# Attention values and sums in one TensorE pass, parted by DMA, with reordered scores and stack copies

## The chip, the cores and the metric

The kernel runs on one core of a Trainium2 chip. The metric is device time in microseconds (us), the median of three runs. The core has five engines that work in order, each on its own list, and meet at semaphores: TensorE (PE, with its weight loads shown as PEld), VectorE (DVE), ScalarE (ACT), GpSimd (POOL) and SyncE (SP, which only issues DMA).

## The reference, cut to what matters

Two decoder layers run over x of 8 sequences of 128 tokens by 128 features. Each has attention blocks and a mixture-of-experts block. The attention, with 16 heads of 8 features, comes in four kinds: a cross attention with rotary embedding (layer 0), a "long" and a "segment" self-attention that are fused, and a "given" attention with a mask (layer 1). All four compute, per sequence and head:

```python
scores = jnp.einsum('bhqd,bhkd->bhqk', q, k) / jnp.sqrt(jnp.asarray(dh, x.dtype))
if mask is not None:
    scores = jnp.where(mask[:, None, :, :], scores, jnp.asarray(-1000000000.0, x.dtype))
attn = jax.nn.softmax(scores, axis=-1)
out = jnp.einsum('bhqk,bhkd->bhqd', attn, v)
out = out.transpose(0, 2, 1, 3).reshape(b, s, d)
return out @ w_out.T + b_out
```

## The kernel before

The kernel has straight-line phases: recurrence and entry, `attention_b` (four cross pairs), the first expert loop, `attention_de` (four long and four segment pairs in turn, then four given pairs), and the second expert loop. A pair is two sequences; s = 0 or 1 names a sequence in it, and n = p.n + s is the running number of a unit, 32 units in all. 16 heads make two halves of 8, one PSUM tile `sc[half]` of 128x1024 each.

The order in every attention phase is written out by hand in one function `stage(r, p, q, ...)` for each engine, called once a stage. In a stage, r is the pair whose projections are made, p the pair whose scores and maxima are made, and q the pair that is finished (its second unit's transposed scores, its weighted values, its output projection); `late` is the segment pair whose fusion is still open, `ahead` and `last` are the two stages that run into the expert loop. Every engine walks its list in order, so what waits at a list's head stops all behind it.

A unit goes through these steps.

1. POOL splits queries and keys into stacks (`split_high`, `split_low`); PE transposes them (`stack_T`), ACT copies them to `qkT` (`stacks`, L639).
2. PE computes `scores` (L861) into `sc[0]`, then `sc[1]`; DVE takes the maxima (L1391, 1 for each half) and writes them into two spare rows of the query stack (L1398, L1400).
3. PE transposes the stack again (`stack_maxima`, L895), ACT copies it to `qmT` (`stacks_m`, L643).
4. PE computes the transposed scores with the maxima taken off (`scores_T`, L861), into the same `sc[half]`; ACT exponentiates into `probs` (L624).
5. PE makes the weighted values (`numerators`, L912, against `v_pad`) and, in a second pass over the same `probs`, the sums (`sums`, L919, against `ones_pad`): 16 f32 matmuls each with 32 columns of weights, two records each. The results AV and SUMS lie side by side in the PSUM bank `bk6`.
6. DVE takes the reciprocal of SUMS (L1406) and multiplies AV with it (L1412): `normalise`. PE then makes the output: `outputs` for cross and given pairs, `late_projections` for a long and its segment pair, whose fusion follows a stage later (`late_transposes`, `late_fusion`).

`scores` of a half must wait for the exponentials that last used that half (`u_exp`), and `scores_T` of half 0 for the maxima of the pair that follows (`u_max`). PE's list in a stage before the change runs: scores(p,0,0), scores_T(q,1,1), stack_T(p,1), normed(r), late_transposes, scores_T(q,1,0), scores(p,0,1), inputs(r,0), numerators(q,1), stack_maxima(p,0), sums(q,1), late_fusion, scores(p,1,0), scores_T(p,0,1), stack_T(r,0), scores_T(p,0,0), scores(p,1,1), inputs(r,1), late_projections or outputs(q), numerators(p,0), stack_maxima(p,1), sums(p,0). DVE's runs: maxima(p,0,0), normalise(q,0), maxima(p,0,1), rotate or counts, norm_stats, maxima(p,1,0), outputs(late), normalise(q,1), maxima(p,1,1), and the rest (inputs of segments or masks, rotate, short_rows, alone, norm_apply, outputs(q)). SP issues only loads here: contexts, masks and expert weights.

Of the kernel before, what the change touches and what calls it, by code (L numbers as in the profile page):

```python
# [49 lines left out]
H, HD = 16, 8  # L50
# [30 lines left out]
def program(nc, A, out):  # L81
    ctx = ExitStack()
    with ctx:
# [6 lines left out]
        def sem(name):  # L90
# [39 lines left out]
        mix_rep = sb("mix_rep", [128, B, D])  # L130
# [19 lines left out]
        p_lo = sb("p_lo", [128, 2, 2, 1024], F16)  # L150
        inv_sum = sb("inv_sum", [128, 2, S])
# [4 lines left out]
        lone = sb("lone", [128, 2, 2])  # L156
        lone_x = sb("lone_x", [128, 2, D])
# [57 lines left out]
        AV, SUMS = bk6[:, 0:128], bk6[:, 128:256]  # L215
        own = lambda a: a.rearrange("p (i c) -> p i c", c=40)[:, :, 0:HD]
# [23 lines left out]
        u_st, u_exp, u_vpad, u_av, u_rsum, u_norm = (  # L240
            sem("u_" + n) for n in ("st", "exp", "vpad", "av", "rsum", "norm"))
# [105 lines left out]
        def _(sp):  # L347
# [25 lines left out]

            with sp.Fori(1, E0ALL // DEPTH) as p:
# [13 lines left out]
            for e in range(2):  # L388
                sp.dma_start(w1[:, e, :], A["w1"][e]).then_inc(ld_w1[e], 16)
            for i in range(2, B // 2):  # L390
                sp.wait_ge(u_vpad, given(i - 2).n + 2)
                sp.wait_ge(e_any, 3 * (i - 2) + 1)
                load_pair(i)

# [14 lines left out]
        def _(pool):  # L409
# [27 lines left out]
            pool.memset(v_pad[:, :, :, :], 0.0)  # L437
            pool.memset(ones_pad[:, :], 0.0).then_inc(ready, 1)
            pool.wait_ge(ready, 3)
            pool.memset(own(ones_pad[:, :]), 1.0)  # L440
# [16 lines left out]
            def copy_values(p, s):  # L457
# [11 lines left out]
                pool.tensor_copy(v_pad[:, s, :, :].rearrange("p g (i c) -> p g i c", c=40)[:, :, :, 0:HD],  # L469
                                 v.rearrange("p (g i c) -> p g i c", g=G, c=HD)).then_inc(u_vpad, 1)  # L470
# [106 lines left out]
        def _(act):  # L577
# [59 lines left out]
            def stacks(n, s):  # L637
                act.wait_ge(u_stack_ps, n + 1)
                act.activation(qkT[:, s, :, :].rearrange("p a b -> p (a b)"), bk7h, ACT.Copy).then_inc(u_qkT, 1)  # L639
# [5 lines left out]

            def stage(r, p, q, nxt=None, late=None, ahead=None, last=None):
                if q:
                    exp(q.n + 1, 1)
                if r and r.kind in ("cross", "long"):
                    evac_xT(xnT[:, :], rows_of(r), (XT_B if r.kind == "cross" else XT_D) + r.i + 1)  # L650
                if q:
                    exp(q.n + 1, 0)
# [1245 lines left out]
```

## Time and profile before

| | |
|---|---|
| runs | 485.23 us median of 3 (483.99 to 487.8) |
| profiled execution | 485.42 us, its span 483.6 us |
| PE busy / PEld / DVE / ACT / POOL | 88% / 58% / 75% / 56% / 34% of the span |
| mean granted clock of PE | 0.965 |
| attention_b, about | 40 to 108 us of the span |
| attention_de, about | 200 to 385 us of the span |

The span runs from the first to the last instruction of the profiled execution; 1.8 us of its time lie outside. Busy shares are means over phases with different limits, so a stage is to be read by itself. A stage is counted here from the first maxima (L1391) of one pair to the first of the next. Of attention_de the stages are called by r: an L stage (r long, p segment), an S stage (r segment, p long), and given stages (p given).

### The profile page before, as it was taken

The page shows a single profiled execution, that of the slowest core. Times are in us where ns is not written, and L with a number is a line of the kernel's source. Part 1 is how long each engine was busy: PE and PEld are TensorE (multiplying, and loading weights), DVE is VectorE, ACT ScalarE, POOL GpSimd, SP SyncE. Part 2 cuts the span into 40 slices and gives each one's busy share as a digit, 9 for nine tenths or more (in the row PEclk, how much of TensorE's full clock was granted, in tenths as well). Part 3 has the DMA queues.
Part 4 walks back from the last instruction along what each step waited for, and adds up shares of the span by engine and source line. Part 5 has one row for each costly group of instructions (what it writes and reads, how often), then busy time and mean ns, then how long its engine had stood idle before and what let it go on. Part 6 is the DMA issues. An engine that isn't in the chain of part 4 may idle for free.

```text
span 483.6 us, 14168 instructions
## 1 busy us (share of the span) xinstructions
PE 427.8 (88%) x5669; PEld 279.1 (58%) x5669; DVE 361.4 (75%) x906; ACT 269.8 (56%) x399; POOL 163.6 (34%) x297
## 2 busy tenths in 40 slices
PE   8997888898679999878887987789989999999996
PEld 3554665665346666446565655545554556777775
DVE  3766477678898888657868688467666785999995
ACT  2513555552746777266656666335455577777763
POOL 6113323302458877442424324122334011211110
PEclk9899699899999999979999999699999999999999
DMA  8000000000011141000000000000000001121101
GB/s 273 2 2 11 13 19 18 20 3 0 16 35 50 49 112 67 2 1 3 2 3 3 3 1 3 1 23 3 24 3 1 3 3 43 54 78 47 44 1 45
DMA packets 9082, 13.10 MB, mean 27 GB/s; under 512 B 1466, under 2 KB 7490, under 8 KB 9026
## 3 DMA queue, kind: packets, MB, share of 16 engines
q1 hardware_dynamic: 8884, 12.25, 8.3%
q8 instruction: 41, 0.67, 0.6%
q14 instruction: 13, 0.11, 0.1%
q10 hardware_dynamic: 144, 0.07, 0.1%
HBM read 11.79 MB, written 0.52 MB: 25 GB/s over the span
## 4 chain that ended last, share of the span: by engine, by line
PE 61%; DVE 26%; ACT 4%; issue 4%; POOL 3%; DMA 1%; DVEq 0%; POOLq 0%; ACTq 0%
DVE smax L1391 10%; PE bk L919 5%; PE sc L861 4%; PE bk L912 3%; PE bk L1242 3%; PE bk L1232 3%; PE bk L1234 3%; DVE inv_sum L1406 3%; PE sc L1092 3%; PE sc L1094 3%; PE sc L1093 3%; PE bk L895 2%; PE bk L963 2%; DVE gated L1733 2%; PE bk L786 2%
## 5 line engine op out<-in xcount | busy, mean ns | idle before, releaser
L1391 DVE TENSOR_REDUCE smax<-sc 128x8 f32<-128x1024 f32 x64 | 78.1, 1220 | 60.2 <-PE sc L861 60.2
L624 ACT ACTIVATE probs<-sc 128x1024 f32<-128x1024 f32 x64 | 65.2, 1025 | 58.8 <-PE sc L861 58.6
L1721 DVE SCALAR_TENSOR_TENSOR x_all<-bk,comb,x_all 128x128 f32<-128x128 f32 x192 | 53.7, 342 | 1.4 <-PE bk L1242 1.3
L545 POOL TENSOR_TENSOR gated_lo<-gated,gated_hi 128x512 f16<-128x512 f32 x36 | 41.7, 1160 | 27.7 <-ACT gated_hi L705 26.4
L740 ACT ACTIVATE probs<-sc,w 128x512 f32<-128x512 f32 x64 | 40.8, 686 | 15.5 <-PE sc L1094 15.4
L912 PE MATMUL bk<-probs,v_pad 128*32 128x128 f32 x1024 | 37.1, 289 | 4.2 <-issue 2.9
L1799 DVE TENSOR_TENSOR p_lo<-probs,p_hi 128x1024 f16<-128x1024 f32 x32 | 38.4, 1223 | 2.9 <-ACT p_hi L747 2.4
L452 POOL TENSOR_TENSOR w_lo<-w,w_hi 128x1024 f16<-128x1024 f32 x8 | 18.0, 2250 | 60.1 <-ACT w_hi L620 60.1
L861 PE MATMUL sc<-qmT,qkT 32*128 32x128 f16 x512 | 26.1, 221 | 13.4 <-DVE smax L1391 12.7
L643 ACT ACTIVATE qmT<-bk 128x512 f16<-128x512 f16 x32 | 19.1, 597 | 32.9 <-PE bk L895 32.9
L919 PE MATMUL bk<-probs,ones_pad 128*32 128x128 f32 x1024 | 37.1, 289 | 0.0
L639 ACT ACTIVATE qkT<-bk 128x1024 f16<-128x1024 f16 x32 | 32.6, 1020 | 7.9 <-PE bk L840 7.9
L705 ACT ACTIVATE gated_hi<-gated 128x512 f16<-128x512 f32 x36 | 22.6, 630 | 25.0 <-DVE gated L1733 24.9
L1191 PE MATMUL bk<-w_hi,gated_hi 128*128 128x128 f16 x144 | 26.0, 219 | 9.8 <-issue 3.8
L912 PEld LDWEIGHTS bk<-probs,v_pad 128*32 128x32 f32 x1024 | 28.0, 115 | 10.9 <-issue 9.3
L1406 DVE RECIPROCAL inv_sum<-bk 128x128 f32<-128x128 f32 x32 | 30.4, 949 | 1.8 <-PE bk L919 1.8
L489 POOL CAST q_stack<-qkv 128x256 f16<-128x256 f32 x16 | 6.4, 402 | 72.4 <-PE bk L895 32.1
L919 PEld LDWEIGHTS bk<-probs,ones_pad 128*32 128x32 f32 x1024 | 28.1, 116 | 3.9 <-issue 1.0
L1232 PE MATMUL bk<-w_hi,p_hi 128*128 128x128 f16 x256 | 30.3, 219 | 0.0
L1234 PE MATMUL bk<-w_lo,p_hi 128*128 128x128 f16 x256 | 30.3, 219 | 0.0
L861 PEld LDWEIGHTS sc<-qmT,qkT 32*128 32x128 f16 x512 | 15.4, 94 | 25.2 <-issue 24.2
L861 PE MATMUL sc<-qkT 24*128 24x128 f16 (+1 forms) x512 | 26.3, 221 | 0.6 <-ACT probs L624 0.6
(256 smaller groups left out, 1070.5 us busy)
## 6 DMA issues: line engine op xcount, KB each, us to landing
w<-in_w SPq DMA_DIRECT2D x8, 514.0 KB, 4.0
w<-in_w SPq DMA_DIRECT2D x18, 192.0 KB, 2.3
wd<-in_wd SPq DMA_DIRECT2D x1, 644.0 KB
x_all<-in_x SPq DMA_DIRECT2D x2, 256.0 KB, 3.5
ctxT<-in_ctx_t SPq DMA_DIRECT2D x4, 128.0 KB, 2.9
ctx_tok<-in_ctx SPq DMA_DIRECT2D x4, 128.0 KB, 2.1
mask_in<-in_mask SPq DMA_DIRECT2D x4, 128.0 KB, 2.5
out<-x_all SPq DMA_DIRECT2D x1, 512.0 KB, 3.2
```

The lines of the kernel that those rows point to most:

```text
L545: pool.tensor_tensor(gated_lo[:, k % DEPTH, :], gated[:, k % DEPTH, :], gated_hi[:, k % DEPTH, :], ALU.subtract).then_inc(c_glo, 1)
L624: act.activation(probs[:, n % 2, half, :], sc[half][:, :], ACT.Exp, scale=HD ** -0.5).then_inc(u_exp, 1)
L740: act.activation(hid[:, k % 2, fc, :], (bank_a, bank_b, bank_c, bank_d)[fc], ACT.Gelu, bias=w1[:, k // 2, 1024 + fc:1025 + fc]).then_inc(f ...
L861: mm = pe.matmul(sc[half][:, jj * 512 + g * 128:jj * 512 + (g + 1) * 128], stationary(r, g), moving(r, g), start=not mask, stop=True, skip ...
L912: pe.matmul(AV[32 * g:32 * g + 32, :], v_pad[:, s, g, 32 * i:32 * i + 32], probs[:, s, i // 2, c], start=i == J - 1, stop=i == 0)
L919: mm = pe.matmul(SUMS[32 * g:32 * g + 32, :], ones_pad[:, 32 * i:32 * i + 32], probs[:, s, i // 2, c], start=i == J - 1, stop=i == 0)
L1232: pe.matmul(dst, hid_hi[:, h, fc, t], w1_hi[:, slot, c], start=b == 0 and fc == 0, stop=False, skip_group_check=True)
L1234: pe.matmul(dst, hid_hi[:, h, fc, t], w1_lo[:, slot, c], start=False, stop=False, skip_group_check=True)
L1391: dve.tensor_reduce(smax[:, s, 8 * half:8 * half + 8], sc[half][:, :].rearrange("p (h k) -> p h k", k=S), X, ALU.max).then_inc(u_max, 1)
L1406: dve.reciprocal(inv_sum[:, s, :], SUMS).then_inc(u_rsum, 1)
L1721: op = dve.scalar_tensor_tensor(x_all[:, bb, :], (bk4, bk5)[k % 2][:, b * 128:(b + 1) * 128], w, x_all[:, bb, :], ALU.mult, ALU.add)
L1799: dve.tensor_tensor(hid_lo[:, k % 2, fc, :], hid[:, k % 2, fc, :], hid_hi[:, k % 2, fc, :], ALU.subtract).then_inc(f_lo, 1)
```

## The change

- `numerators` and `sums` become one function `weigh`, called for each half: `v_pad` now holds, for each head, its 8 value columns interleaved with columns of ones, so that 16 f32 matmuls give values and sums in alternate rows of `bk6[:, 0:256]` (half 0 in the first 128 columns, half 1 in the others). `ones_pad` is gone.
- ACT copies that to `weighted_sb` (`weighted_out`); SP issues two DMAs for each unit from SBUF to SBUF (`move_weighted`) that put the even rows to `num_sum[:, s, 0]` and the odd ones to `num_sum[:, s, 1]`; `normalise` waits for both (`u_moved`) and reads SBUF. The output weights are permuted to the new order of rows on the host, and the given pairs' addition does it by its access pattern.
- PE: scores(r,0,0) moves from the head of the next stage to before the last `weigh`; scores(p,0,1) goes ahead of scores_T(q,1,0), scores(p,1,1) ahead of scores_T(p,0,0), scores(p,1,0) to right after stack_maxima(p,0). Outputs and late projections are made for each unit; the first comes before scores(p,1,1). late_transposes moves behind stack_T(r,0), late_fusion to the stage's end.
- ACT: stacks(r,0) goes between the two exponentials of (p,0); stacks(p,1) and the evacuation of the long output move up. `qkT` has three buffers (its space is shared with `mix_rep`).
- DVE: normalise(q,0) goes behind maxima(p,0,1) and rotate or counts, maxima(p,1,1) directly behind maxima(p,1,0), normalise(q,1) behind that and the inputs; short_rows and its buffers `lone`, `lone_x` (now two) move a stage later.
- SP: the 64 DMAs stand in its list in the order of the units; those of attention_b stand ahead of the reloads of the expert weights.

```diff
-        v_pad = sb("v_pad", [128, 2, G, 160])
-        ones_pad = sb("ones_pad", [128, 160])
-        qkT = sb("qkT", [128, 2, 8, S], F16)
+        v_pad = sb("v_pad", [128, 2, 2 * G, 96])
+        qkT = sb("qkT", [128, 3, 8, S], F16)
...
+            def move_weighted(n):
+                s = n % 2
+                sp.wait_ge(u_avs, n + 1)
+                if n >= 2:
+                    sp.wait_ge(u_norm, n - 1)
+                for half in range(2):
+                    sp.dma_start(num_sum[64 * half:64 * half + 64, s, :, :], weighted_sb[:, s, half, :])\
+                      .then_inc(u_moved[s], 16)
+            for n in range(UNITS_D):
+                move_weighted(n)
             with sp.Fori(1, E0ALL // DEPTH) as p:
...
+            def weighted_out(n, s):
+                act.wait_ge(u_av, n + 1)
+                if n >= 2:
+                    act.wait_ge(u_moved[s], 32 * (n // 2))
+                act.activation(weighted_sb[:, s, :, :], WEIGHTED.rearrange("p (h q) -> p h q", h=2), ACT.Copy)\
+                   .then_inc(u_avs, 1)
...
                 if q:
+                    weighted_out(q.n, 0)
                     exp(q.n + 1, 1)
+                if late:
+                    act.wait_ge(d_short_ps, late.i + 1)
+                    act.activation(longT[:, :, :].rearrange("p s t -> p (s t)"), bk4[:, 0:256], ACT.Identity,
...
+                if q:
+                    weighted_out(q.n + 1, 1)
+                if p:
+                    exp(p.n, 1)
...
+                if r and p:
+                    stacks(r.n, 0)
                 if p:
                     exp(p.n, 0)
...
+            def weigh(n, s, half, r):
+                if half == 1:
+                    pe.wait_ge(u_vpad, n + 1)
+                    if n >= 1:
+                        pe.wait_ge(u_avs, n)
+                    if r and r.kind == "cross":
+                        pe.wait_ge(v_sb, r.n + 2 - s)
+                pe.wait_ge(u_exp, 2 * n + 2 - half)
+                for jj in range(2):
                     for g in range(G):
+                        c = slice((jj * G + g) * 128, (jj * G + g + 1) * 128)
+                        mm = pe.matmul(WEIGHTED[32 * g:32 * g + 32, 128 * half:128 * half + 128],
+                                       v_pad[:, s, 2 * g + half, 32 * jj:32 * jj + 32], probs[:, s, half, c],
+                                       start=jj == 0, stop=jj == 1)
+                if half == 0:
+                    mm.then_inc(u_av, 1)
...
             def stage(r, p, q, nxt=None, late=None, ahead=None, last=None):
-                if p:
-                    scores(p, 0, 0)
...
-                if late:
-                    late_transposes(late)
+                if p:
+                    scores(p, 0, 1)
                 if q:
                     scores_T(q, 1, 0, p)
...
-                if p:
-                    scores(p, 0, 1)
...
                 if q:
-                    numerators(q.n + 1, 1, r)
+                    weigh(q.n + 1, 1, 1, r)
                 if p:
                     stack_maxima(p, 0, True)
+                    scores(p, 1, 0)
                 if q:
-                    sums(q.n + 1, 1)
-                if late:
-                    late_fusion(late)
+                    weigh(q.n + 1, 1, 0, r)
                 if p:
-                    scores(p, 1, 0)
                     scores_T(p, 0, 1, True)
...
+                if late:
+                    late_transposes(late)
+                if q and q.kind == "segment":
+                    late_projection(q, r, 0)
+                elif q and q.kind == "cross" and not last:
+                    output(q, 0)
                 if p:
+                    scores(p, 1, 1)
                     scores_T(p, 0, 0, True)
-                    scores(p, 1, 1)
...
+                if p:
+                    weigh(p.n, 0, 1, r)
+                    stack_maxima(p, 1, r)
+                if r:
+                    scores(r, 0, 0)
+                if p:
+                    weigh(p.n, 0, 0, r)
+                if late:
+                    late_fusion(late, r)
                 if q and q.kind == "segment":
-                    late_projections(q, r)
...
+                    late_projection(q, r, 1)
...
             def normalise(q, s):
                 n = q.n + s
-                dve.wait_ge(u_av, n + 1)
-                dve.reciprocal(inv_sum[:, s, :], SUMS).then_inc(u_rsum, 1)
+                dve.wait_ge(u_moved[s], 32 * (n // 2) + 32)
+                dve.reciprocal(inv_sum[:, s, :], num_sum[:, s, 1, :]).then_inc(u_rsum, 1)
...
                 if p:
                     maxima(p, 0, 0)
-                if q:
-                    normalise(q, 0)
...
+                if q:
+                    normalise(q, 0)
+                if late:
+                    short_rows(late)
...
                 if p:
                     maxima(p, 1, 0)
-                if late:
-                    outputs(late)
+                if p:
+                    maxima(p, 1, 1)
...
                 if q:
                     normalise(q, 1)
...
-                if p:
-                    maxima(p, 1, 1)
+                if late:
+                    outputs(late)
```

## Rows read from the trace of the kernel before

**Rows 1.** The page: busy shares of the engines; the chain by engine and line.

```profile
PE 427.8 (88%) x5669; PEld 279.1 (58%) x5669; DVE 361.4 (75%) x906; ACT 269.8 (56%) x399; POOL 163.6 (34%) x297
...
PE 61%; DVE 26%; ACT 4%; issue 4%; POOL 3%; DMA 1%; DVEq 0%; POOLq 0%; ACTq 0%
DVE smax L1391 10%; PE bk L919 5%; PE sc L861 4%; PE bk L912 3%; PE bk L1242 3%; PE bk L1232 3%; PE bk L1234 3%; DVE inv_sum L1406 3%; PE sc L1092 3%; PE sc L1094 3%; PE sc L1093 3%; PE bk L895 2%; PE bk L963 2%; DVE gated L1733 2%; PE bk L786 2%
```

**Rows 2.** Windows by stage: from:to, length, busy PE PEld DVE ACT POOL, clock, DMA.

```profile
73.36:88.47 15.11, 13.18 (x240) 9.23 (x240) 10.34 (x20) 8.47 (x12) 4.50 (x13) 1.00 0.06 16
257.66:270.72 13.06, 10.88 (x232) 7.61 (x230) 10.85 (x27) 8.23 (x11) 5.36 (x16) 1.00 0.01 3
270.72:285.06 14.34, 12.15 (x246) 8.92 (x247) 10.07 (x22) 8.56 (x13) 3.91 (x11) 1.00 0.01 3
298.11:316.99 18.88, 14.47 (x232) 10.10 (x233) 10.86 (x25) 7.40 (x9) 4.93 (x15) 0.73 0.01 2
...
58.32:103.00 44.68, 38.13 (x705) 27.01 (x705) 33.41 (x71) 24.07 (x33) 12.85 (x30) 0.96 0.06 16
218.55:298.11 79.56, 67.30 (x1406) 48.19 (x1407) 62.55 (x141) 50.12 (x68) 27.55 (x79) 1.00 0.01 3
316.99:378.00 61.01, 54.38 (x930) 31.69 (x931) 42.56 (x93) 30.20 (x35) 18.97 (x42) 1.00 0.04 11
```

**Rows 3.** Groups by line: busy us, mean ns of one, idle before and its releaser.

```profile
L1391 DVE TENSOR_REDUCE smax<-sc 128x8 f32<-128x1024 f32 x64 | 78.1, 1220 | 60.2 <-PE sc L861 60.2
L624 ACT ACTIVATE probs<-sc 128x1024 f32<-128x1024 f32 x64 | 65.2, 1025 | 58.8 <-PE sc L861 58.6
L919 PE MATMUL bk<-probs,ones_pad 128*32 128x128 f32 x1024 | 37.1, 289 | 0.0
L1406 DVE RECIPROCAL inv_sum<-bk 128x128 f32<-128x128 f32 x32 | 30.4, 949 | 1.8 <-PE bk L919 1.8
L1412 DVE TENSOR_TENSOR aoT<-bk,inv_sum 128x128 f32<-128x128 f32 x32 | 9.3, 292 | 2.3 <-DVE inv_sum L1406 0.5
L657 ACT ACTIVATE shortT<-bk 128x256 f32<-128x256 f32 x4 | 1.5, 378 | 0.0
```

**Rows 4.** The chain inside one S stage: start, length, what.

```profile
258.88 0.88 DVE inv_sum L1406
...
259.84 0.29 DVE aoT L1412
...
262.22 1.01 PE bk L919 x32
263.23 0.35 PE sc L861 x14
```

**Rows 5.** The chain inside one cross stage.

```profile
79.34 1.01 PE bk L919 x32
...
87.09 1.01 PE bk L919 x32
```

**Rows 6.** DMA issues: KB each and us to landing; below, SP's issue times.

```profile
ctx_tok<-in_ctx SPq DMA_DIRECT2D x4, 128.0 KB, 2.1
mask_in<-in_mask SPq DMA_DIRECT2D x4, 128.0 KB, 2.5
...
w<-in_w SPq DMA_DIRECT2D x8, 514.0 KB, 4.0
...
L383 SPq DMA_DIRECT2D ctx_tok<-in_ctx x4: 328/333/432, 176.8 to 339.7; - x4
```

**Rows 7.** The chain at the end of attention_de.

```profile
382.99 0.92 PE bk L919 x32
384.01 0.97 DVE inv_sum L1406
```

**Rows 8.** The line of the sums (L919) alone, in the stage with the low clock.

```profile
298.11:316.99 18.88, 3.87 (x64) 2.77 (x64) 0.73 0.01 2
```

More of the change, by code:

```diff
@@ L389, in _ @@
                 sp.dma_start(w1[:, e, :], A["w1"][e]).then_inc(ld_w1[e], 16)
+            for n in range(UNITS_D, given(0).n):
+                move_weighted(n)
             for i in range(2, B // 2):
@@ L393, in _ @@
                 load_pair(i)
+                for n in range(given(i - 2).n, given(i - 1).n):
+                    move_weighted(n)
+            for n in range(given(B // 2 - 2).n, given(B // 2 - 1).n + 2):
+                move_weighted(n)
             with sp.Fori(1, E1 // 2) as p:
@@ L654, in stage @@
                     values_in(r, 0)
+                if r and r.kind in ("long", "segment"):
+                    inputs(r, 0)
+                if p:
+                    stacks_m(p.n, 0)
+                if q:
+                    weighted_out(q.n + 1, 1)
+                if p:
+                    exp(p.n, 1)
                 if late:
@@ L658, in stage @@
                        .then_inc(d_shT, 1)
+                if r and p:
+                    stacks(r.n, 0)
                 if p:
-                    stacks(p.n + 1, 1)
-                if r and r.kind in ("long", "segment"):
-                    inputs(r, 0)
-                if p:
-                    stacks_m(p.n, 0)
-                    exp(p.n, 1)
                     exp(p.n, 0)
@@ L669, in stage @@
                         values_in(r, 1)
-                    stacks(r.n, 0)
+                    if not p:
+                        stacks(r.n, 0)
                     if r.kind == "cross" and not p:
@@ L1040, in late_transposes, with late_fusion @@
                 mm.then_inc(d_shT_ps, 1)
-            def late_fusion(late):
+            def late_fusion(late, r):
                 pe.wait_ge(d_shT, late.i + 1)
+                if r.kind == "long":
+                    pe.wait_ge(d_lx, 9 * r.i + 2)
                 for s in range(2):
@@ L1157, in stage @@
                     pe.wait_ge(r_low, ROUTED[last] + 1)
-                if q and q.kind == "segment":
-                    late_projections(q, r)
-                elif q and q.kind != "long":
-                    outputs(q)
-                if p:
-                    numerators(p.n, 0, r)
-                    stack_maxima(p, 1, r)
-                    sums(p.n, 0)
+                if p:
[3 more added lines that the diff above has]
+                    scores(r, 0, 0)
+                if p:
+                    weigh(p.n, 0, 0, r)
+                if late:
+                    late_fusion(late, r)
+                if q and q.kind == "segment":
+                    late_projection(q, r, 1)
+                elif q and q.kind == "cross":
+                    if last:
+                        output(q, 0)
+                    output(q, 1)
+                elif q and q.kind == "given":
+                    output(q, 0)
+                    output(q, 1)
                 if ahead:
@@ L1661, in stage @@
                     maxima(p, 1, 0)
-                if late:
-                    outputs(late)
                 if last == LN_C:
                     route_scores(0)
+                if p:
+                    maxima(p, 1, 1)
+                if r and r.kind == "given":
+                    inputs_given(r, q)
+                if r and r.kind == "cross":
+                    rotate(r, 1)
+                if r and r.kind == "long":
+                    inputs_segment(segment(r.i))
                 if q:
```

158 lines of the change are left out of this document (69 added, 89 removed).

## The prediction

> **What bounds the kernel now.** I read the page first, for who is busy and what the chain of work that ended last is made of. PE is busy 88% of the span and 61% of the chain is PE's, 26% DVE's [rows 1]. The sums (L919) alone hold 5% of the chain, some 24 us of 483.6, of the 37.1 us that they are busy [rows 1, 3]. Then I read the windows by stage, since the phases differ [rows 2]. In a cross stage PE is busy 13.18 of 15.11 us, in the four stages from 316.99 on 54.38 of 61.01: there PE's list is the bound. In the six L and S stages from 218.55 on PE is busy 67.30 of 79.56 and DVE 62.55, so neither is: their stage is a loop, and I read the chain inside one [rows 4]. It goes from the first maxima through the reciprocal and product of `normalise` (258.88 to 260.13, 1.25 us) to the second maxima, and from there over stack_maxima to the sums of another unit (1.01 us), only behind which the scores (0.35) stand that the next maxima wait for. DVE and ACT lose most of their idle time there: 60.2 us before the maxima and 58.8 before the exponentials, both waiting for PE's scores [rows 3]. In a cross stage both sums, 1.01 us each, lie on the chain [rows 5].
>
> The windows that I need: three cross stages 44.68 us, six L and S stages 79.56, the stage into the given pairs 18.88 (clock 0.73), four stages with p given 61.01 [rows 2]. They hold 6, 12, 2 and 8 of the 32 units' sums; each phase's entry and end hold the other four.
>
> **The change, part by part.** *One pass for two.* 1024 of 2048 records go, 37.1 us of PE's busy time [rows 3]; `weigh` has the count and shape of the numerators. What the path gains is worked out by stage.
>
> *L and S stages.* The chain loses two things: `normalise` no longer parts the maxima, and no sums stand ahead of the scores. What is late next is DVE's own list. It was busy 62.55/6 = 10.43 us a stage and idle 2.84 [rows 2]; its work stays, since reciprocal and product (949 and 292 ns) only change their source to SBUF. I followed the new lists by hand with the durations of the rows: behind the tail of the maxima DVE still meets gaps between dependent instructions (0.02 to 0.1 us each, some 0.6 a stage), and once a stage it waits for the loop through `sc[1]`, transposed scores, exponential (1.03), scores, for some 0.9. That is 11.93 a stage, 71.6 for six, a gain of 8.0. Bounds: with the gaps alone 11.03 a stage, a gain of 13.4; with all idle time kept, none.
>
> *Cross stages.* PE loses 2.02 a stage. It gets back part as waits: output(q,1) now waits at the end of PE's list for normalise(q,1), which DVE does behind the rotation, and DVE's outputs(q), behind it, hold up the next first maxima. In my walk the stage comes to 14.2 of 15.1: I take 0.9 a stage, 2.7 for three; bounds 0 and 3 x 2.02 = 6.1.
>
> *Given stages.* The same 2.02 a stage; mask passes and scores stay on PE, and output(q,1), outputs(q) and norm_apply come ahead of the second maxima. My walk gives 14.0 for a stage of 61.01/4 = 15.25; I take 1.15, 4.6 for four; bounds 0 and 8.1.
>
> *The stage 298.11 to 316.99.* At the lower clock level its two sums are busy 3.87 us, both behind stack_maxima [rows 8]. I take 3.0; bounds 0 and 3.9.
>
> *Entries.* Their two sums are worth 37.1/32 = 1.16 each; half of that, 1.2 in all, since these stages wait for their inputs. Bounds 0 and 2.3.
>
> *The way over DMA.* New on ACT: 32 copies of 128x256 out of PSUM, 0.38 each by the nearest copy (L657), 0.76 a stage on an engine busy 8.4 of 13.3 [rows 2, 3]. New on SP: 64 DMAs of 64 KB. The trace has none from SBUF to SBUF; the nearest, loads of 128 KB, take 2.1 and 2.5 us to land and 0.33 to issue [rows 6]. From below nothing lands in less than no time, from above the 514 KB loads took 4.0. I take 2.1, since size and queue are nearest, so 0.33 + 2.1 + 0.1 for hops = 2.5 us from copy to semaphore. In mid-stage this is covered: between copy and `normalise` lie on the way an exponential (1.03), scores, one or two maxima (1.22 each) and the tail with the spare rows (0.5), 3.5 us in the tightest case, an S stage's second unit. SP's other work is hidden too: expert reloads, first issued early in attention_b, now wait behind its eight moves, but still before the loop that needs them. At the end of a phase nothing covers it. There the reciprocal follows the last sums at once (384.01 after 382.99 + 0.92) [rows 7]; now copy 0.38, 2.5 for the moves and a hop come between, less the sums' 0.92: 2.0 later, twice, 4.0. Bounds: 1.0 (no landing time to speak of) and 3.9 each (4.0 to land).
>
> *At no cost:* the copy of stacks(r,0) between the exponentials fills ACT's wait for the second (if not covered, it delays an exponential by its 1.02); POOL's strided copy of the values stays on an engine busy 34% [rows 1]; the given addition in two parts costs DVE 0.2 four times, inside its wait for PE.
>
> *Sum.* 8.0 + 2.7 + 4.6 + 3.0 + 1.2 - 4.0 = 15.5. The profiled execution took 485.42 (span 483.6 and 1.8 outside), 0.2 above the median of 485.23, so 469.8 either way: **470 us**. All bounds at their best would make 13.4 + 6.1 + 8.1 + 3.9 + 2.3 - 2.0 = 31.8, or 453.6.
>
> **The rivals.** *More than that (a).* The second maxima directly behind the first let the whole loop close up to DVE's list everywhere. For: DVE's 62.55 of 79.56 leaves room. Against: hops remain. Halfway to the best bounds and beyond: 453 to 461.
>
> *Heads of lists (b).* late_projection(q,0) and output(q,0) stand ahead of scores(p,1,1), and both wait for a `normalise` that is now later. If they come 0.7 late in each of 14 stages, 10 us are lost: 480. Against: `normalise` stands before the third maxima, some 1.3 us ahead of need.
>
> *The sums were filling (c).* PE does them where it would wait anyhow; then the change doesn't do what it says, and the ends cost their 4.0: 489. For: PEld is busy only 58%, and in an L or S stage one sums of two is off the chain. Against: L919 holds 5% of the chain [rows 1]. The Trainium skill speaks for this one (Perfetto Trace Analysis, Identifying the Most-Contended Engine): a busy matmul row is no good measure of how close TensorE is to its limit, the busy share of the weight loads is. By that rule PE has 42% to spare; by the chain the sums bind all the same.
>
> *The clock (d).* PE with less work falls to its lower level more often. For: the stage at clock 0.73 took 18.88, where its neighbours take 13.06 to 15.25, so some 4.7 us more [rows 2]. PE's share of an L or S stage drops from 85% to (67.30 - 13)/71.6 = 76%, near that stage's 77%. Against: at the lower level the same work fills PE again. Half such a loss in half of 14 stages: 7 x 2.35 = 16.5, so 486. The Trainium skill (TensorE: Matmul & The Clock Gate, HAM oscillation) says the same in general: bursts of matmuls parted by waits for a transfer let the clock drop again and again. Whether the trace agrees is seen only after; before, steady stages hold 1.00.
>
> *The move is long (e), the slower side.* `normalise` waits in DVE's list for the DMA, and maxima stand behind it. The cover is 3.5 us from copy to `normalise` at its tightest. Each us more costs up to 1 us in each of 16 stages, so from 3.5 + 15.5/16 = 4.5 us on the change loses. At 5.3, twice what I take: 29 us more, 499. For: no transfer of this kind is in the trace, and 514 KB took 4.0. Against: the 128 KB loads, 2.1.
>
> **How the numbers follow.** Forecast 0.58 (its own range 461 to 478, by half the bounds of the L, S, cross and given terms), (a) 0.10, (b) 0.07, (c) 0.06, (d) 0.08, (e) 0.11. A measurement of this kernel can tell about 1% from no change, so faster means under 480.4 and slower over 490.1, (b) counted as faster. Faster 0.58 + 0.10 + 0.07 = 0.75; within 1%: (c) and (d), 0.14; slower: (e), 0.11. The range 455 to 486 leaves out (e), (c) and the lower third of (a), 0.2.
>
> **What would show it.** Right: L919 is gone from the page; six L and S stages take about 72 us with DVE idle 1.5 a stage, and the maxima follow one another without a reciprocal; moves land 2 to 2.5 us after their issue; the reciprocal waits for DMA only in the two last stages, some 3 us each. Wrong: reciprocals in mid-stage wait for DMA (e); clock below 0.95 in the L and S stages (d); stages as long as before with PE idle ahead of output or projections (b), or idle ahead of scores (c). The step that I trust least is the 0.9 us of waiting left in DVE's list, as it rests on many hops.

## The result: a gain of 1%, and where the rest of the forecast went

The changed kernel takes 481.83 us (median of 17 executions, 475.24 to 502.15), the kernel before 484.39 beside it (17, 482.85 to 487.8). The ratio is 0.991, with a 95% interval of 0.988 to 0.994. The forecast was 470 us, a ratio of 0.97. Executions of the changed kernel differ far more from each other than those of the kernel before, and they differ by the clock that TensorE was granted; the ratio leaves the most disturbed ones out, and by the plain medians the gain is 2.6 us.

The profiled execution took 480.07 us with a span of 478.3. First its page: busy shares, and the chain that ended last by engine and by line.

```profile
PE 415.5 (87%) x4645; PEld 257.5 (54%) x4645; DVE 363.7 (76%) x910; ACT 280.1 (59%) x431; POOL 164.9 (34%) x297
...
PE 58%; DVE 22%; ACT 8%; issue 5%; POOL 3%; DMA 2%; SPq 0%; DVEq 0%; POOLq 0%; ACTq 0%
DVE smax L1439 6%; PE bk L949 5%; PE sc L899 5%; ACT probs L647 3%; PE bk L1290 3%; PE bk L1280 3%; PE bk L1282 3%; PE sc L1130 3%; PE sc L1131 3%; PE sc L1132 3%; PE bk L1014 2%; PE bk L933 2%; PE bk L995 2%; PE bk L824 2%; PE sc L888 2%
```

The sums are gone as a line of 5%, and DVE's share of the chain fell from 26 to 22% [rows 1]. New on the chain is ACT, with 8% instead of 4%. The groups by line (busy us, mean ns of one | idle before and its releaser) say where:

```profile
L1439 DVE TENSOR_REDUCE smax<-sc 128x8 f32<-128x1024 f32 x64 | 77.7, 1216 | 41.7 <-PE sc L899 41.6
L647 ACT ACTIVATE probs<-sc 128x1024 f32<-128x1024 f32 x64 | 65.5, 1027 | 30.9 <-PE sc L899 30.5
L949 PE MATMUL bk<-probs,v_pad 128*32 128x128 f32 x1024 | 46.5, 308 | 3.1 <-ACT qkv L653 2.6
L1454 DVE RECIPROCAL inv_sum<-num_sum 128x128 f32<-128x128 f32 x32 | 30.3, 946 | 10.6 <-DMA num_sum<-weighted_sb 10.5
...
L673 ACT ACTIVATE weighted_sb<-bk 128x256 f32<-128x256 f32 x32 | 12.3, 384 | 18.6 <-PE bk L949 18.6
```

DVE's idle time before the maxima fell from 60.2 to 41.7 us and ACT's before the exponentials from 58.8 to 30.9 [rows 3]: the loop did close up. But PE's 1024 records of `weigh` were busy 46.5 us, where as many records of the sums had been busy 37.1 [rows 3]. One part of that is the clock, as the windows by stage show (from:to, length, busy PE, PEld, DVE, ACT, POOL, then the granted clock); another is told under the L and S stages below. The first line is the changed kernel's two steady cross stages, then its six L and S stages, the stage into the given pairs, three given stages:

```profile
51.40:80.64 29.24, 24.11 (x376) 15.67 (x374) 22.89 (x45) 18.95 (x32) 11.40 (x29) 1.00 0.07 21
211.97:293.05 81.08, 73.10 (x1060) 45.87 (x1060) 63.11 (x139) 55.52 (x84) 27.65 (x78) 0.87 0.08 23
293.05:308.67 15.62, 11.79 (x167) 7.36 (x162) 11.22 (x28) 8.80 (x12) 4.50 (x12) 0.78 0.07 21
...
308.67:356.38 47.71, 38.13 (x513) 20.20 (x514) 33.14 (x72) 24.48 (x33) 17.24 (x41) 0.93 0.10 27
```

and of the kernel before the same first and last ones, which the forecast's rows did not part so:

```profile
58.32:88.47 30.15, 26.27 (x480) 18.49 (x480) 21.82 (x45) 16.94 (x24) 9.80 (x25) 1.00 0.06 16
```

```profile
316.99:363.95 46.96, 41.59 (x709) 24.51 (x710) 31.99 (x67) 24.00 (x28) 15.22 (x38) 1.00 0.05 14
```

The six L and S stages, where the forecast put more than half of the gain, take 81.08 us, 1.5 longer than before, and their clock is 0.87 where it was 1.00 [rows 2].

**The clock as a measure.** The clock has two levels, 1.2 and 2.4 GHz, so an execution spent 2 x (1 - mean clock) x span at the lower one. The changed kernel's 17 executions lie on one line: 475.24 us with 45 us at the lower level, 481.83 with 61, 494.8 with 103, 502.15 with 123. The slope is 0.32 us for each us at the lower level, and pooled over all kernels below it is 0.32 too; single kernels, some of them with few executions or a narrow range, lie between 0.22 and 0.44. So I give each kernel a *cleared time*: its time less 0.32 for each us at the lower level, averaged over its executions. Within one kernel the cleared time differs by 1 to 3 us either way, where the times differ by up to 27. (The expectations quoted below used each kernel's own line, which gives up to 1 us more or less.) It is a way to compare the kernels' lists with the clock taken out, not a time that any of them reaches.

| kernel | executions | time, us | us at the lower level | cleared, us |
|---|---|---|---|---|
| before (beside the trials) | 40 | 482.9 to 486.3 | 26 to 40 | 474.2 |
| changed | 17 | 475.2 to 502.2 | 45 to 125, median 65 | 461.6 |
| e1_warm | 5 | 475.4 to 494.2 | 27 to 84 | 466.2 |
| e2_early | 7 | 474.5 to 498.4 | 46 to 118 | 459.8 |
| e3_nodma | 4 | 473.4 to 496.6 | 44 to 116 | 459.4 |
| e4_sums | 4 | 494.1 to 502.6 | 31 to 54 | 484.7 |
| e5_fill | 10 | 477.3 to 488.4 | 24 to 58 | 469.2 |
| e6_fill_early | 4 | 475.5 to 483.2 | 20 to 38 | 470.0 |
| e7_before_quarter | 4 | 470.9 to 476.4 | 38 to 57 | 458.5 |
| e8_copy_back | 4 | 483.3 to 510.6 | 67 to 151 | 461.9 |
| e9_order_back | 4 | 489.0 to 510.5 | 70 to 142 | 466.8 |
| e10_late_norm | 4 | 473.9 to 493.6 | 38 to 100 | 461.6 |
| e11_all | 4 | 472.2 to 479.3 | 40 to 60 | 460.0 |
| e12_more | 6 | 467.3 to 477.2 | 16 to 50 | 461.4 |
| e13_no_copy | 5 | 469.5 to 496.5 | 47 to 134 | 454.7 |

Cleared, the change is worth 474.2 - 461.6 = 12.6 us, against 15.5 in the forecast. The median of the time at the lower level went from 33 to 65 us, so the clock takes 0.32 x (65 - 33) = 10 of them back. That is the theory to test: the gain is there, and TensorE, with the sums gone, loses its clock more often. Its rivals: the clock only goes along with a chain that is longer than forecast; the sums were filling; the moves or the new order cost the time.

**Where the clock falls.** PE's instructions at the top of one S stage of the changed kernel (start, duration, what; in brackets idle time before it and its releaser), and the windows of the time up to it and behind it:

```profile
223.69 0.39 PE L878 MATMUL bk<-ident_h,k_stack 128*128 128x128 f16 x4
224.73 0.40 PE L899 MATMUL sc<-qkT 24*128 24x128 f16 x8 [0.66 <-ACT probs L647]
226.32 0.56 PE L899 MATMUL sc<-qmT,qkT 32*128 32x128 f16 x8 [1.19 <-DVE smax L1439]
...
223.00:226.40 3.40, 1.55 (x36) 1.04 (x30) 3.33 (x7) 2.24 (x3) 1.48 (x6) 1.00 0.15 46
226.40:240.00 13.60, 13.60 (x133) 7.66 (x135) 8.55 (x23) 6.59 (x9) 4.25 (x11) 0.50 0.04 12
```

PE waits for the exponential ahead of `scores(p,0,1)`, issues 0.40 us, and waits again for the first maxima ahead of `scores_T(q,1,0)`; DVE is busy 3.33 of those 3.40 us. Right behind it the clock is at 1.2 GHz for 13.6 us. The falls at 267.4, 281.0 and 294.7 us begin at the same place of a stage. Ahead of the last the two waits are much the same (0.66 and 1.22 us). Ahead of 281.0 they are 0.66 and 0.15 us, and ahead of 267.4 only these; both of these falls last 3.4 us:

```profile
266.31 0.40 PE L899 MATMUL sc<-qkT 30*128 30x128 f16 x8 [0.32 <-ACT probs L647]
266.88 0.40 PE L899 MATMUL sc<-qmT,qkT 32*128 32x128 f16 x8 [0.18 <-DVE smax L1439]
```

### The profile page after: what moved, and what is told of

Same layout as the page of the kernel before. It is cut to its first block, busy times and chain, and to the rows that moved or that the text cites. A ratio compares the mean times of both kernels' runs of the same rounds, so it can differ in the third digit from the quotient of the medians.

```text
span 478.3 us, 12285 instructions
## 1 busy us (share of the span) xinstructions
PE 415.5 (87%) x4645; PEld 257.5 (54%) x4645; DVE 363.7 (76%) x910; ACT 280.1 (59%) x431; POOL 164.9 (34%) x297
## 4 chain that ended last, share of the span: by engine, by line
PE 58%; DVE 22%; ACT 8%; issue 5%; POOL 3%; DMA 2%; SPq 0%; DVEq 0%; POOLq 0%; ACTq 0%
DVE smax L1439 6%; PE bk L949 5%; PE sc L899 5%; ACT probs L647 3%; PE bk L1290 3%; PE bk L1280 3%; PE bk L1282 3%; PE sc L1130 3%; PE sc L1131 3%; PE sc L1132 3%; PE bk L1014 2%; PE bk L933 2%; PE bk L995 2%; PE bk L824 2%; PE sc L888 2%
## 5 line engine op out<-in xcount | busy, mean ns | idle before, releaser
L1439 DVE TENSOR_REDUCE smax<-sc 128x8 f32<-128x1024 f32 x64 | 77.7, 1216 | 41.7 <-PE sc L899 41.6
L647 ACT ACTIVATE probs<-sc 128x1024 f32<-128x1024 f32 x64 | 65.5, 1027 | 30.9 <-PE sc L899 30.5
L568 POOL TENSOR_TENSOR gated_lo<-gated,gated_hi 128x512 f16<-128x512 f32 x36 | 41.7, 1159 | 27.7 <-ACT gated_hi L743 26.5
L949 PE MATMUL bk<-probs,v_pad 128*32 128x128 f32 x1024 | 46.5, 308 | 3.1 <-ACT qkv L653 2.6
L1454 DVE RECIPROCAL inv_sum<-num_sum 128x128 f32<-128x128 f32 x32 | 30.3, 946 | 10.6 <-DMA num_sum<-weighted_sb 10.5
L899 PE MATMUL sc<-qkT 24*128 24x128 f16 (+1 forms) x512 | 27.3, 229 | 7.1 <-ACT probs L647 7.1
L439 POOL TENSOR_SCALAR ln_var<-mv 128x2 f32<-128x2 f32 (+1 forms) x18 | 4.5, 249 | 69.8 <-DVE mv L1340 69.5
L899 PEld LDWEIGHTS sc<-qkT 24*128 24x128 f16 (+1 forms) x512 | 15.9, 97 | 21.8 <-issue 18.7
L512 POOL CAST q_stack<-qkv 128x256 f16<-128x256 f32 x16 | 6.4, 399 | 60.2 <-ACT qkv L658 25.1
L1130 PE MATMUL sc<-xT_hi,w_hi 128*128 128x512 f16 x64 | 24.6, 384 | 2.0 <-DVE xT_lo L1570 2.0
```

What stands on the lines that cost most here:

```text
L568: pool.tensor_tensor(gated_lo[:, k % DEPTH, :], gated[:, k % DEPTH, :], gated_hi[:, k % DEPTH, :], ALU.subtract).then_inc(c_glo, 1)
L647: act.activation(probs[:, n % 2, half, :], sc[half][:, :], ACT.Exp, scale=HD ** -0.5).then_inc(u_exp, 1)
L899: mm = pe.matmul(sc[half][:, jj * 512 + g * 128:jj * 512 + (g + 1) * 128], stationary(r, g), moving(r, g), start=not mask, stop=True, skip ...
L949: mm = pe.matmul(WEIGHTED[32 * g:32 * g + 32, 128 * half:128 * half + 128], v_pad[:, s, 2 * g + half, 32 * jj:32 * jj + 32], probs[:, s, h ...
L1130: pe.matmul(bank, w1_hi[:, slot, c], xT_hi[:, t], start=True, stop=False)
L1439: dve.tensor_reduce(smax[:, s, 8 * half:8 * half + 8], sc[half][:, :].rearrange("p (h k) -> p h k", k=S), X, ALU.max).then_inc(u_max, 1)
```

## Experiments

**e1: idle passes at the two waits.** `warm(bank, count)` issues matmuls of an identity matrix whose result nobody reads. Here and below the edits are cut to the lines that matter.

```diff
 def stack_T(p, s):
+    if s == 1: warm(bk7[:, :], 2)         # f16 passes of 128x512
...
 def scores(p, s, half):
+    if s == 0 and half == 1 and n: warm(sc[1][:, 0:512], 2)
```

> The changed kernel with four idle TensorE passes of 128x512 f16 in each stage, at the two places where its TensorE waits most: two ahead of stack_T(p,1), whose copy stands behind an exponential anyway, and two ahead of scores(p,0,1), whose next instruction waits for maxima(p,0,0). If the clock is the cause (the chain has the predicted gain, and lower-clock stretches that begin right behind these waits give it back), the granted clock goes from 0.936 to 0.96 or more and the time to 470 to 476 us. If the clock only accompanies a chain that is longer than predicted, the passes are work that adds up: 481 to 490 us at whatever clock.

475.4 to 494.2 us. Two executions had the expected clock (0.965 and 0.971) and, nearly, the time (476.6 and 475.4). The others did not; the profiled one held the clock through all six L and S stages but lost it for 30.7 us in the cross stages. Cleared, the passes cost 4.6 us. Something of both halves of the expectation came: with passes there the clock held in the L and S stages, and they add up.

**e2 and e3: the ends and the moves.**

```diff
+if ahead: weighted_out(p.n, 0)            # e2: ahead of evac_parts(ahead, 0)
...
-dve.wait_ge(u_moved[s], 32 * (n // 2) + 32)
+dve.wait_ge(u_avs, n + 1)                 # e3, and no DMA: values and sums are left out of what follows
```

> The changed kernel, but at the two ends ScalarE copies the second-last product out ahead of the parts of the next layer (weighted_out(p.n,0) ahead of evac_parts), not behind them. If the ends cost what their chain shows (product done at 90.59 us, copy at 93.39; 368.18 and 370.71 at the other end), 2 to 5 us in all: 477 to 480 us. If something else ends last there (the normalise is only one of several things that arrive late), no difference: 481 to 483 us.

> The changed kernel without its 32 moves: normalise waits for ScalarE's copy alone and reads a tile of ones in place of the parted rows, so values and sums are left out of what follows. If the moves are hidden in mid-stage and stand open only at the two ends, 2 to 6 us less: 476 to 480 us. If the wait for the moves shapes VectorE's list all along, 10 us less or more: below 472 us.

Cleared, the early copy gains 1.8 us and leaving the moves out 2.2. The times themselves (medians 481.8 and 486.2) hide that under the clock. In the changed kernel's trace DVE's list waits for moves at two instructions only:

```profile
DVE inv_sum L1454 <- DMA num_sum<-weighted_sb: 10.5, 2, 6.3
```

10.5 us in total, the longest 6.3, both at an end; all moves in mid-stage are hidden. The chain at the end of attention_de:

```profile
370.83 0.28 ACT weighted_sb L673
...
371.13 0.53 SPq L385
...
371.71 2.13 DMA num_sum<-weighted_sb
...
373.86 0.96 DVE inv_sum L1454
```

From the copy's end at 371.11 to the reciprocal are 2.75 us, where the forecast had 2.5.

The profile of e2 happens to show the other kind of fall. Its windows ahead of the clock's fall in the cross stages and after it:

```profile
43.50:47.50 4.00, 2.73 (x28) 1.74 (x27) 3.75 (x11) 2.63 (x5) 1.40 (x4) 1.00 0.00 0
47.50:108.90 61.40, 57.30 (x547) 35.01 (x551) 33.09 (x69) 28.28 (x42) 15.46 (x37) 0.50 0.06 17
```

For 61.4 us, nearly all the rest of attention_b, the clock stays at the lower level though PE is busy 57.30 of them. The kernel before falls at about the same place (10.2 us at 1.2 GHz from 46.8 on), but comes back. The pauses alone don't decide it: the changed kernel's own profile has the same ones there (0.37 us for ScalarE and 1.12 for GpSimd in both), with PE as little busy, and its clock stays at the full level until 89.9 us:

```profile
42.10:46.10 4.00, 2.71 (x28) 1.00 0.00 0
```

**e4 and e7: what the sums are worth, in either order.** e4 gives the changed kernel as much work as the sums were; e7 takes three quarters of their records from the kernel before, so that its sums are incomplete.

```diff
 # e4, in weigh, half 0, ahead of its own products
+for k in range(2): for jj in range(2): for g in range(G):
+    pe.matmul(bk6[32*g:32*g+32, 256:384], v_pad[...], probs[:, s, k, c], ...)
...
 # e7, in sums of the kernel before
-for i in FROM_LAST:
+for i in (0,):
```

> The changed kernel with as much TensorE work as the sums were (16 more products of 32 rows for each of the 32 units, into unused columns, ahead of the last half of weigh). If the sums only kept the engine busy (their time was free and their loss lowers the clock), the clock returns to 0.96 and the time is 476 us or less. If their time lay on the path, as predicted, 32 units of some 1.28 us less what waits absorb: 490 to 505 us. Around 482 us if what the clock gives is what the work takes.

> The kernel before with only a quarter of the sums' products (those of one head of four), in its own order, without moves: so three quarters of the passes over the weights for the sums are left out and nothing else changes. If the sums lay on the path, 9 to 16 us less at the clock of before (0.965): 468 to 475 us, and above that by 0.32 us for each us at the lower clock that their absence brings. If they only filled waits, 484 us or more at any clock. If their absence alone lowers the clock, 0.95 or less here too, without any change of order.

e4: 494.1 to 502.6 us, as the second case of its expectation has it, cleared 23.1 more than the changed kernel, with the clock nearly that of before (31 to 54 us at the lower level). Its whole attention_b, with the sums' work back:

```profile
40.00:106.00 66.00, 54.77 (x949) 37.73 (x948) 44.77 (x97) 36.02 (x56) 18.94 (x45) 0.97 0.07 21
```

e7: 470.9 to 476.4 us, cleared 15.7 less than before, with 38 to 57 us at the lower level instead of 26 to 40. The line of the sums in e7, to be held against [rows 3]:

```profile
L919 PE MATMUL bk<-probs,ones_pad 128*32 128x128 f32 x256 | 15.2, 314 | 0.0
```

Of the 37.1 us that the sums were busy 21.9 are gone, and 15.7 of them show in the time. So the sums lay on the path in both orders; that they were filling is refuted. And their absence alone, with no change of order and no move, lets the clock fall more often. e7 does the same as the change does, without the change's other parts, and its cleared time is 3 us better with a quarter of the sums still in it: the rest of the change costs something.

**e5 and e6: passes only where PE waits for others.**

```diff
 def stack_T(p, s):                        # ahead of the wait for GpSimd's split
+    if s == 0 and n >= 2: warm(bk7[:, :], 3)
...
 def stack_maxima(p, s, following):        # ahead of the wait for the maxima
+    if s == 0: warm(bk7[:, :], 2)
```

> The changed kernel with idle TensorE passes of 128x512 f16 only where the engine waits for VectorE or GpSimd: three ahead of the wait of stack_T(r,0) for GpSimd's split, two ahead of the wait of stack_maxima(p,0) for the maxima. If the passes fall into waits and hold the clock, 0.96 or more and 468 to 474 us. If the clock follows from something else than idle TensorE, 0.94 or less and 480 us or more, as without them. If they lie in the way, some 4 us above the changed kernel at the same clock, as the four of the first trial did (466 us at a clock without falls, against 461).

> Those passes, one more each ahead of stack_T(p,1) and scores(p,0,1), and the early copy at the two ends. If all that was found so far adds up: a clock of 0.965 or more and 468 to 473 us, faster than both kernels. If passes cost more than the clock gives: 478 us or more.

e5: 477.3 to 488.4 us, 24 to 58 at the lower level, cleared 7.6 us over the changed kernel. e6 the same with fewer falls (20 to 38) and 8.4. The passes hold the clock better and give back what it yields. The third of the expectations for e5 holds: they lie in the way, and by 7.6 us instead of 4. Two steady L and S stages show how little room PE has there; the first line is the changed kernel, the second e5:

```profile
240.29:265.52 25.23, 22.88 (x376) 14.86 (x364) 21.16 (x49) 18.89 (x29) 9.63 (x27) 1.00 0.08 23
```

```profile
239.23:264.16 24.93, 23.47 (x358) 14.88 (x355) 21.10 (x49) 18.24 (x28) 9.38 (x26) 1.00 0.08 23
```

At the full clock PE is busy 22.88 of 25.23 us without any pass, 91%.

In the cross stages the passes do something else. With three passes ahead of `stack_T(r,0)` (e5, e6 and the later e11 and e12), none of 24 executions had more than 60.2 us at the lower level; without them, in the changed kernel and in e2, e3, e8, e9, e10 and e13, 20 of 45 had more than 90 (e1, with its passes elsewhere, had up to 84). Where those us lie only a profile shows: the three profiles with over 100 of them (e2, e8, e13) have 58 to 61 in one stretch of the cross stages. The 4 us in which e2's PE was busy 2.73 are filled in e5, at about the same place:

```profile
43.00:47.00 4.00, 3.54 (x37) 1.92 (x36) 3.15 (x10) 2.77 (x4) 2.25 (x7) 1.00 0.00 0
```

**e8 and e9: the order undone.**

```diff
 # e8
-if r and p: stacks(r.n, 0)
 if p: exp(p.n, 0)
+if r and p: stacks(r.n, 0)
...
 # e9, and the same for scores(p, 1, 1)
-if p: scores(p, 0, 1)
 if q: scores_T(q, 1, 0, p)
+if p: scores(p, 0, 1)
```

> The changed kernel with the transposed scores ahead of the scores again, at both places of a stage (scores_T(q,1,0) ahead of scores(p,0,1), scores_T(p,0,0) ahead of scores(p,1,1)). If the new order is what makes TensorE stand twice in a row at the top of a stage and lets the clock fall there, the clock rises to 0.955 or more and the time falls to 473 to 478 us. If the new order hides a wait, as the change means it to, 3 to 8 us more than the changed kernel at the same clock.

> The changed kernel with the copy of the next pair's stack (stacks(r.n,0)) behind both exponentials again. If that place is worth what the chain of the changed kernel suggests (the copy starts scores(r,0,0) and so the next stage's first maxima), 0.5 to 1 us a stage, some 5 to 12 us more than the changed kernel at the same clock (466 to 473 us where no clock is lost, against 461). If ScalarE's list has room, no difference at the same clock (within 2 us).

e9 is 5.2 us worse, cleared, and falls more (70 to 142 us). So the scores ahead of the transposed scores hide a wait as the change means them to, and this order is not what lets the clock fall. In the profiled executions the given stages suffer most; the three of e9 take 56.52 us at a clock of 0.76, against 47.71 at 0.93:

```profile
305.94:362.46 56.52, 46.38 (x514) 23.47 (x516) 33.48 (x71) 24.18 (x33) 17.24 (x41) 0.76 0.08 22
```

In e8 the cleared time is the changed kernel's (461.9): the place of the copy is worth nothing in ACT's list. Its four executions had 67 to 151 us at the lower level; with four I can't say whether the place of the copy does that.

**e10: the reciprocal out of the way of the maxima.**

```diff
 if p: maxima(p, 0, 0)
+if r and r.kind == "segment" and r.i: normalise(long(r.i - 1), 1)
 ...
-if q: normalise(q, 1)
+if q and not (r and r.kind == "long"): normalise(q, 1)
```

> The changed kernel with the normalise of a long pair's second half put off on VectorE until behind the first maxima of the next stage, in the three stages in which the segment codes stand in the same place. If VectorE's lateness there is what TensorE waits 1.2 us for ahead of scores_T(q,1,0), and what the clock falls behind, that wait goes to 0.3 us or less, the clock rises to 0.95 or more, and the time falls by 3 us for the waits and 3 to 8 for the clock: 470 to 477 us. If the clock falls for want of work altogether, it falls elsewhere: 0.94 or less, 477 to 481 us.

The wait for the maxima is gone at this place, and the clock holds through the six stages:

```profile
226.37 0.40 PE L899 MATMUL sc<-qkT 24*128 24x128 f16 x8 [0.66 <-ACT probs L647]
226.76 0.40 PE L899 MATMUL sc<-qmT,qkT 32*128 32x128 f16 x8
...
213.58:287.27 73.69, 65.01 (x1060) 42.30 (x1060) 62.45 (x139) 55.24 (x84) 27.22 (x78) 0.99 0.08 25
```

73.69 us where the changed kernel took 81.08 and the forecast said 71.6. But two of four executions had 94 and 100 us at the lower level and took 491.4 and 493.6. They have no profile; that they fell in the cross stages, which this edit doesn't touch, is read from the profiles of e2, e8 and e13 and not shown. Cleared, nothing is gained that I can tell (461.6), and the expected 3 us for the waits did not come.

**e11 and e12: what was found, together.** e11 has the late reciprocal, the early copy, and passes only in the cross stages ahead of `stack_T(r,0)` and in the given stages ahead of `stack_maxima(p,0)`, three each. e12 adds passes at three more waits.

> That, with the early copy at the two ends, and with idle TensorE passes only where the changed kernel's TensorE waits longest: three ahead of stack_T(r,0) in the cross stages (waits of 0.6 to 1.1 us for GpSimd), three ahead of stack_maxima(p,0) in the given stages. If passes in waits cost nothing and the clock holds, 0.96 or more and 468 to 473 us. If a pass costs what it takes wherever it stands, 476 to 480 us.

> The kernel with the late normalise, the early copy and the few idle passes, with passes at three more places behind which the clock still fell there: five ahead of stack_maxima(p,0) of the last cross pair and of the first long pair (waits of 1.1 and 1.2 us), four ahead of scores(p,0,1) of the last segment pair (0.7 and 1.2 us). If every wait that is filled takes a fall away, the lower-clock time goes from some 40 us to 20 to 28 and the time to 466 to 470 us. If the falls there come from something else, 471 to 475 us as without them.

e11: 473.58 us (472.2 to 479.3), ratio 0.980 (0.974 to 0.985). e12: 472.19 us (467.3 to 477.2), ratio 0.970 (0.966 to 0.974). By plain medians that is 0.977 and 0.973. Both beat both kernels; between the two, which did not run side by side, I don't choose. e11's passes lie in real waits: its cleared time is 460.0, no worse than e2's. e12 is in between what was expected: 16 to 50 us at the lower level, not 20 to 28. The six L and S stages of e11:

```profile
212.37:286.05 73.68, 63.90 (x1060) 41.82 (x1060) 62.39 (x139) 55.23 (x84) 27.31 (x78) 1.00 0.08 25
```

**e13: neither moves nor copies.**

```diff
-weighted_out(q.n, 0)                      # and weighted_out(q.n + 1, 1)
-dve.wait_ge(u_moved[s], 32 * (n // 2) + 32)
+dve.wait_ge(u_av, n + 1)
```

> The changed kernel without its moves and without ScalarE's 32 copies of the products too: normalise waits for the products alone and reads a tile of ones, so values and sums are left out of what follows, and TensorE's next product waits for no copy. Against the trial without moves alone (458.5 us where no clock is lost): if the copies, 12.3 us of ScalarE, stand on the path as exponentials do, 5 to 9 us less, 450 to 454 us at no loss of clock; if ScalarE's idle time takes them, 458 us at no loss, and 465 to 475 us with the clock's usual loss.

Cleared 454.7, 4.7 less than e3 without the moves alone. So ACT's 32 copies, 12.3 us of its time, are worth 4.7 us together with the waits of PE and DVE for them, which e13 leaves out too. The expectation of 450 to 454 came nearer than that of 458. Three executions took 469.5 to 471.3 us, two 489.7 and 496.5; the profiled one, 489.7, has 58.0 us at 1.2 GHz in the cross stages.

## Why the prediction failed, step by step

The step that failed is the clock. The forecast put nothing for it into the sum, and gave the rival (d), 486 us, a chance of 0.08. Of the 15.5 us, 12.6 arrived and 10 went back. Read with 0.32 us for each us at the lower level, the terms stand so (windows of both traces, in us; where a term spans several stages I kept the forecast's parts together):

| term | forecast | measured, cleared |
|---|---|---|
| six L and S stages | 8.0 | 79.56 - (81.08 - 0.32 x 21.3) = 5.3 |
| two steady cross stages | 1.8 | 30.15 - 29.24 = 0.9 |
| three given stages | 3.5 | 46.96 - (47.71 - 0.32 x 6.8) = 1.4 |
| stage into the given pairs | 3.0 | 18.88 - 15.62, less 0.32 x 3.4 = 2.2 |

Not one of the four came whole, and together they came to 9.8 of 16.3 us: the second thing that the forecast had wrong is their size. The first cross stage, which I had counted among the entries, gave more than its share (17.84 to 12.25 us, of which 3.3 were the clock's in the kernel before).

*Rival (d) came true, for a reason near to its own.* Its sign came, a clock below 0.95 in the L and S stages (0.87). It argued from PE's busy share of a whole stage, which was to fall from 85 to 76%. At the full clock it rose, to 87% over the six stages of e11 and to 91% in the changed kernel's steady pair. So it was not that share that fell. The fall at 226.4 us followed 3.4 us in which PE was busy 1.55. "At the lower level the same work fills PE again" was my argument against it, and it was wrong in the cross stages: e2's PE was busy 57.30 of 61.4 us and stayed at 1.2 GHz. The Trainium skill (TensorE: Matmul & The Clock Gate, HAM oscillation) has the pattern, bursts parted by waits, and the traces agree that the clock falls again and again; they differ in the size of the waits, which in its case are transfers of several us and here 0.66 and 1.19 us with 0.40 us of work between them, or only 0.32 and 0.18.

*Rival (c), that the sums were filling, is refuted* by e4 (23.1 us) and e7 (15.7). The chain of the kernel before gave the sums 24 us [rows 1], and that was the right reading. The rule of the Trainium skill (Perfetto Trace Analysis, Identifying the Most-Contended Engine), by which the share of the weight loads tells TensorE's room, would have had 42% to spare; the measurement decides against it here. PE's list is in order, and it was the list that bound.

*L and S stages: near in size once the clock holds.* 11.93 us a stage were forecast, 73.69 / 6 = 12.28 measured in e10, a gain of 5.9 in six stages instead of 8.0. But the bound was misread. I took DVE's list for what is late next; in the changed kernel's steady pair DVE is busy 21.16 of 25.23 us and PE 22.88. The waiting in DVE's list that I trusted least was 2.0 us a stage, not 1.5. And PE did not get the room that the forecast gave it. Without the sums it was to be busy 67.30 - 13 us in the six stages; in e11, at the full clock and with no passes there, it is busy 63.90. The step behind this is that `weigh` "has the count and shape of the numerators". It does its 32 records in two groups of 16, and the new order also parts scores from transposed scores. In the kernel before both ran side by side (8 records of each, in turn, start between 236.13 and 236.34 us, the next instruction at 236.58; the next such group takes 0.35 us); in e11 8 records of scores alone take from 228.71 to 229.03. PE's busy time in these lines alone, first the scores and transposed scores, then the numerators, over the six stages of the kernel before:

```profile
218.55:298.11 79.56, 11.57 (x384) 7.78 (x384) 1.00 0.01 3
218.55:298.11 79.56, 12.97 (x384) 9.78 (x384) 1.00 0.01 3
```

and in e11, with `weigh` for the numerators:

```profile
212.37:286.05 73.68, 17.27 (x400) 10.68 (x400) 1.00 0.08 25
212.37:286.05 73.68, 16.20 (x400) 9.45 (x400) 1.00 0.08 25
```

That is 8.9 us more, for 4% more records, where the sums had been 13.0. What it costs in time no run shows by itself. With the copies (4.7) and the moves (2.2) it is the candidate for what lies between the 23.1 us that the sums are worth in e4 and the 12.6 that arrived.

*The copies were costed at nothing in mid-stage, and cost 4.7 us with the waits for them* (e13 against e3). The work that I named as their cover, ACT's idle time of 4.9 us a stage, was the idle time of the stage as it was; in the shorter one ACT waits for exponentials 30.9 us in all instead of 58.8, so that a copy of 0.38 ahead of an exponential can delay it; no run parts that from the waits.

*The moves: right.* Landed in 2.1 us, hidden in mid-stage, open at the two ends, together 2.2 us (e3) where I had 4.0. Rival (e), a long move, is refuted; so is the form of (b) that I gave: PE waits nowhere in mid-stage ahead of `late_projection`. In the end of attention_b the reciprocal waited 6.3 us, because the copy stood behind `evac_parts` in ACT's list; I had not walked ACT's list there. Moved forward (e2), it gives 1.8 us back.

What stays open is why the same pauses let the clock fall in one execution and not in another, and why the clock, once at 1.2 GHz in the cross stages, at times comes back after 10 us and at times stays for 60 with PE busy all along. In the kernel before and in e4, with 16 more products for each unit, it always came back (44 executions, at most 54 us in all); the runs don't tell which property of that work does it.

## What to carry to other kernels

When work is taken from TensorE, read where its list will wait afterwards, and watch the granted clock there over many executions: here two waits in a row were a place at which the clock fell often, but not each time. A forecast made at one clock holds for that clock only. Ask too whether a new order parts groups of matmuls that used to run side by side. Compare executions by their time at the lower level before judging an edit, since here edits of 2 to 8 us were hidden under 27 us of clock. Idle passes pay where they stand in a real wait (e11, e12) and cost some 40% of their time where the list is nearly full (e5: 7.6 us for 77 passes of 0.24).

## What was not expected of the hardware

Each us at 1.2 GHz cost this kernel 0.32 us, pooled over all versions. The clock fell behind pauses of 0.66 and 1.19 us and once behind 0.32 and 0.18, but not each time behind the same pauses; in three profiles (e2, e8, e13) it stayed at 1.2 GHz for 58 to 61.4 us, in e2 with TensorE busy 93% of that time. Eight scores and eight transposed scores in turn took 0.35 to 0.45 us together, eight scores alone 0.32 (e11). The same program spent between 45 and 125 us at the lower level from one execution to the next, while with the sums in it 40 executions stayed between 26 and 40.
